# Keys normalised in place during the expert loop, each head's slice brought by a DMA

**Trace summary.** The page is one execution under the profiler, slowest core; times in us unless marked ns, Lnnn a source line. Parts: engine busy times, 40 slices in busy tenths (PEclk is TensorE's granted clock), DMA queues, the critical chain, the costliest instruction groups (busy, mean ns, idle before and its releaser), DMA issues.

```text
span 594.9 us, 10188 instructions
## 1 busy us (share of the span) xinstructions
PE 564.7 (95%) x3116; PEld 475.5 (80%) x3116; DVE 452.1 (76%) x897; ACT 316.9 (53%) x694; POOL 312.1 (52%) x307
## 2 busy tenths in 40 slices
PE   6999999999999999986999999999999999888996
PEld 3798788888888888875888888878888888777885
DVE  3877587888778887667788888888888888955544
ACT  3856434334343343355666666766666777563432
POOL 4444365766656755215556666656677777630000
PEclk9997999999999999999899999999999999999998
DMA  7700322121121210000122222111111111110002
GB/s 226 289 2 1 86 101 79 62 88 53 61 85 56 88 53 0 0 10 18 37 81 79 79 79 79 62 33 54 54 53 53 53 46 44 36 37 19 0 1 71
DMA packets 24853, 35.82 MB, mean 60 GB/s; under 512 B 3100, under 2 KB 20060, under 8 KB 24572
## 3 DMA queue, kind: packets, MB, share of 16 engines
q1 hardware_dynamic: 24828, 35.51, 18.3%
HBM read 25.93 MB, written 1.18 MB: 46 GB/s over the span
## 4 chain that ended last, share of the span: by engine, by line
PE 90%; DVE 3%; ACT 3%; issue 2%; DMA 1%; POOL 1%; SPq 0%; DVEq 0%; ACTq 0%
PE bank L276 25%; PE bank L277 25%; PE bank L278 24%; PE bank L1381 5%; PE bank L1355 2%; PE bank L1338 2%; PE bank L1177 1%; PE bank L1311 1%; PE bank L1205 1%; PE bank L1317 1%; ACT kraw L600 1%; PE bank L1183 1%; DMA ctxT<-in_ctxT 1%; PE bank L1231 1%; ACT A L608 0%
## 5 line engine op out<-in xcount | busy, mean ns | idle before, releaser
L717 ACT ACTIVATE Pm<-bank,nbias,qsc 128x256 f32<-128x256 f32 x128 | 72.5, 585 | 59.1 <-DVE nbias L1043 59.1
L529 POOL TENSOR_TENSOR Pm<-Pm,prec 128x512 f32<-128x512 f32 x64 | 66.7, 1042 | 53.3 <-DVE prec L1048 53.3
L655 ACT ACTIVATE hidhi<-hid 128x512 fp32r<-128x512 f32 x48 | 30.3, 632 | 117.4 <-DVE hid L959 98.1
L464 POOL TENSOR_TENSOR wlo<-wraw,whi 128x768 fp32r<-128x768 f32 x24 | 44.1, 1840 | 71.9 <-ACT whi L661 71.9
L955 DVE TENSOR_TENSOR act<-act,CE 128x512 f32<-128x512 f32 x48 | 65.2, 1358 | 18.1 <-ACT act L649 18.1
L276 PE MATMUL bank<-XThi,wlo 128*128 128x512 f32 x192 | 75.0, 390 | 0.0
L278 PE MATMUL bank<-XTlo,whi 128*128 128x512 f32 x192 | 74.7, 389 | 0.0
L277 PE MATMUL bank<-XThi,whi 128*128 128x512 f32 x192 | 74.7, 389 | 0.0
L1039 DVE TENSOR_REDUCE smax<-bank 128x2 f32<-128x512 f32 x64 | 43.7, 682 | 11.4 <-PE bank L278 11.4
L523 POOL TENSOR_TENSOR qsc<-qss,mhalf 128x4 f32<-128x4 f32 x32 | 32.3, 1010 | 36.9 <-DVE qss L1035 36.9
L476 POOL TENSOR_TENSOR ksq<-kraw 128x512 f32 (+1 forms) x32 | 44.2, 1381 | 14.2 <-DVE kss L839 9.5
(11 more groups left out here) (192 smaller groups left out, 1667.9 us busy)
## 6 DMA issues: line engine op xcount, KB each, us to landing
wraw<-in_moe SPq DMA_DIRECT2D x24, 384.0 KB, 3.0
wqraw<-in_wq SPq DMA_DIRECT2D x32, 128.0 KB, 2.1
phhi<-PHhi SPq DMA_DIRECT2D x32, 128.0 KB, 2.0
phlo<-PHlo SPq DMA_DIRECT2D x32, 128.0 KB, 2.1
CE<-combine SPq DMA_DIRECT2D x7, 512.0 KB
wo<-in_wo SPq DMA_DIRECT2D x1, 2048.0 KB, 13.7
wff<-in_wff SPq DMA_DIRECT2D x10, 192.0 KB, 2.6
x<-in_x SPq DMA_DIRECT2D x2, 512.0 KB, 5.9
```

The source lines that it names most:

```text
L464: nc.gpsimd.tensor_tensor(wlo[t][:], wraw[t][:], f32(whi[t][:]), ALU.subtract).then_inc(w_lo, 1)
L529: nc.gpsimd.tensor_tensor(pm, pm, prec[par][:, b, :].unsqueeze(2).broadcast_to([P, 2, SEQ]), ALU.mult).then_inc(s_norm, 1)
L717: act_(Pm[par][:, b, i, :], bank[4 + b][:, tile_cols(i, SEQ)], ACT.Exp, bias=nbias[:, b, i:i + 1], scale=qsc[par][:, 2 * b + i:2 * b + i + ...
```

**Timings so far.**

| what | value |
|---|---|
| profiled execution, its own time / span | 596.7 us / 594.9 us |
| mean granted TensorE clock | 0.988 of full speed |
| busy in the span: TensorE, DVE, ACT, POOL | 95%, 76%, 53%, 52% |
| 110 to 290 us: TensorE, DVE, ACT, POOL busy | 172.63, 137.99, 74.01, 98.68 us of 180 |
| 420 to 530 us: TensorE, DVE, ACT, POOL busy | 104.21, 96.15, 74.35, 76.27 us of 110 |
| chain that ended last | TensorE 90% of the span |

**Computes.**

```python
x = x + tanh(g_xattn[0]) * L0_xattn(layernorm(x), ctx)
x = x + tanh(g_ffn[0])   * L0_ffn(layernorm(x))          # 32 experts, top 8
x = x + tanh(g_xattn[1]) * L1_xattn(layernorm(x), ctx)   # 16 heads of 128
x = x + tanh(g_ffn[1])   * L1_ffn(layernorm(x))

def L1_xattn(hidden, ctx):
    q = (hidden @ Wq).reshape(B, Sq, H, D)
    k = (ctx @ Wk).reshape(B, Skv, H, D)
    v = (ctx @ Wv).reshape(B, Skv, H, D)
    q, k = rmsnorm(q, gq), rmsnorm(k, gk)   # x * rsqrt(mean(x*x) + eps) * g
    attn = softmax(einsum('bqhd,bkhd->bhqk', q, k) / sqrt(D))
    return einsum('bhqk,bkhd->bqhd', attn, v).reshape(B, Sq, H*D) @ Wo
```

**Change tried.** Each rk part is followed on POOL by a product that normalises the four heads of kraw in place (key_norm), in the expert loop and just ahead of and behind it. In the head loop POOL's product into kn is gone; SyncE issues a DMA from kraw to kn instead, behind the load of the query weights and ahead of the loads of the output product. keys_T waits for that DMA.

```diff
+            def load_kn(n, H, N):
+                if isinstance(N, int) and N == 0:
+                    sp.wait_ge(k_normed, 4 * TILES)
+                else:
+                    sp.wait_ge(k_turned, N)
+                sp.dma_start(kn[:], kraw[:, H * HTILES:(H + 1) * HTILES, bass.ts(n, HD)]).then_inc(kn_ld, 16)
...
                     load_wq(n2, N2)
+                    load_kn(n2, ahead(n, h, 2)[1], N2)
...
             load_wq(0, 0)
+            load_kn(0, 0, 0)
             load_wq(1, 1)
+            load_kn(1, 0, 1)
...
+            def key_norm(m, c, done):
+
+                apart(pool, const, 4)
+                pool.wait_ge(k_scaled, done)
+                kv = kraw[:, bass.ds(m, 1), c * 512:(c + 1) * 512].rearrange("p a (h d) -> p (a h) d", d=HD)
+                r = rk[:, bass.ds(m, 1), c * 4:(c + 1) * 4].rearrange("p a b -> p (a b)")
+                nc.gpsimd.tensor_tensor(kv, kv, r.unsqueeze(2).broadcast_to([P, 4, HD]), ALU.mult).then_inc(k_normed, 1)
...
                             key_scale(*((m + 1, c - 1) if c else (m, 3)))
+                            key_norm(*((m + 1, c - 1, (m + 1) * 4 + c) if c else (m, 3, (m + 1) * 4)))
...
                     key_scale(0, c - 1)
+                    key_norm(0, c - 1, c)
...
             key_scale(TILES - 1, 3)
-
-            def norm_keys(n, H, N):
-
-                nc.gpsimd.tensor_tensor(
-                    kn[:], kraw[:, H * HTILES:(H + 1) * HTILES, bass.ts(n, HD)],
-                    rk[:, H * HTILES:(H + 1) * HTILES, bass.ds(n, 1)].broadcast_to([P, HTILES, HD]),
-                    ALU.mult).then_inc(kn_ok, 1)
-
-            pool.wait_ge(k_scaled, 4 * TILES)
-            pool.wait_ge(down, 2 * EXPERT_TILES)
-            norm_keys(0, 0, 0)
+            key_norm(TILES - 1, 3, 4 * TILES)
...
                 softmax_norm(N, par, 0)
-                if at is None or at + 2 <= LAST:
-                    pool.wait_ge(k_turned, N + 2)
-                    norm_keys(*ahead(n, h, 2))
...
             query_scale(0, 0)
-            pool.wait_ge(k_turned, 1)
-            norm_keys(1, 0, 1)
...
             def keys_T(N):
-                pe.wait_ge(kn_ok, N + 1)
+                pe.wait_ge(kn_ld, 16 * (N + 1))
```

More of the change, by code:

```diff
@@ L253, in flamingo @@
         ph_ld = sem("ph_ld")
-        kn_ok = sem("kn_ok"); k_turned = sem("k_turned"); k_hi = sem("k_hi"); k_lo = sem("k_lo")
+        k_normed = sem("k_normed"); kn_ld = sem("kn_ld"); k_turned = sem("k_turned"); k_hi = sem("k_hi"); k_lo = sem("k_lo")
         q_mm = sem("q_mm"); q_hi = sem("q_hi"); q_lo = sem("q_lo"); q_sq = sem("q_sq")
```

**Estimate beforehand.** It took TensorE to bound both the expert loop and the head loop. 595.0 us less 0.5 plus 0.3 gave about 594.8 us; it predicted 594.7 us, range 591.5 to 598.5 us.

**Outcome.** New time over old: 1.021, so slower.

The changed kernel takes 609.08 us (median, 608.63 to 609.53), the kernel before 596.47 us in the same runs: ratio 1.021, 95% interval 1.0169 to 1.025. It is about 12.6 us slower, where about 0 was forecast; the profiled execution has a span of 606.8 us against 594.9 us.

The account below looks back on a forecast made before the run.

Parts of the forecast that it names:

- Products off TensorE's path in the head loop, gain 0.5 us: Head loop: removing 32 products, 33.7 us of POOL, mostly lengthens POOL's wait for prec; TensorE regains 0.5 us.
- the wait for prec: Head loop: POOL already idles 48.1 us until DVE has prec, and a shorter POOL queue mostly lengthens this.
- The DMA lands in time: Head loop: one 256 KB transfer per head, estimated 3 to 4 us against about 7.6 us, issued one head ahead.
- The two engines hold each other up: Expert loop: POOL's ksq and DVE's act by CE slow each other; products take 1.05 to 1.4 us each.
- A DVE step delayed by 1 to 2 us is hidden by 3.8 us of slack, so the loop costs 0 to 0.5 us: Expert loop: hidlo is ready 3.8 us before TensorE reads it, so delays cost only 0 to 0.5 us.
- POOL's 80 us and DVE's 42 us of idle time: Expert loop: POOL gets 34 to 45 us more with about 80 us idle; DVE has 42 us idle in 180.
- The other side: only where two key parts fall in one tile, 1 us in each group, 602 us: Expert loop: delays exceed 3.8 us, TensorE loses 1 us in each of seven groups, 602 us; slower overall given 0.19.

**Why the prediction was wrong.**

**What happened.** The main cause is that the product on POOL and DVE's act by CE, which both read two operands from SBUF, hold each other up in every expert tile that has one, and that the ring through DVE, ScalarE and POOL had almost nothing to spare. The ring goes from act by CE (the activation times the experts' weights, CE) over hid (the hidden values), hidhi and whi (the high halves of these and of an expert's weights) to wlo (the weights' low half), and back over POOL's squares of the keys and DVE's sums of them, which stand ahead of the next act by CE in DVE's order. Before, while TensorE's lead over it was still growing, it took 24.25 us for a group of three expert tiles, against TensorE's 24.48 us; now a group takes 27.0 us. The lead of about 4 us (before, TensorE came for a wlo 4.1 us after it was done) is gone after two groups, and from then on TensorE waits; 7 x 2.5 - 4 = 13.5 us, and the loop ended 13.6 us later. With the products of the expert loop left out and the rest of the change kept, the kernel took 595.41 us against 596.55 us before. With each product replaced by an operation that occupied POOL as long (1.384 us against 1.392 us on average) but streamed almost nothing, it took 595.37 us against 596.68 us. So a product's length of POOL's time is free there, and the streaming is what the 12.6 us pay for. With a third more of POOL's time (three operations on a few elements, 1.88 us together) the kernel took 2.6 us longer than before, so POOL's room was not large either. With products in the first two tiles of a group alone, POOL waited 1.41 to 2.82 us for ScalarE's whi ahead of each wlo, and a tile still took 8.64 us: there DVE's delay sets the pace, not POOL's own.

The Trainium skill, page "SBUF — State Buffer", section "Who interferes with whom", says that a VectorE instruction with two inputs in SBUF contends with a GpSimd instruction that reads SBUF, and the summary of that page of the Trainium skill that the later one blocks until the earlier is through. The trace agrees for the product: it ran from 191.95 to 193.37 us, act by CE began at 192.38 us and ended at 193.91 us, 0.54 us after it, where it needs 0.69 us by itself. The product had begun while hidlo, which reads two operands from SBUF too, ran until 192.47 us, and took 1.42 us in place of 1.05 us. The trace does not agree for the power on 4 elements, which reads SBUF as well: it ran from 198.67 to 200.23 us, and act by CE took its usual 0.68 us from 199.28 us on; there the measurement decides. The same section of the Trainium skill lets a VectorE instruction with one SBUF input pass, and here hid, one of whose inputs is in PSUM, took its usual 0.69 us in the middle of POOL's squares.

**Products off TensorE's path in the head loop, gain 0.5 us.** The path was right: 33.7 us of POOL work went, and POOL's wait for DVE's sums of the squared queries grew from 35.3 to 64.7 us instead (the wait for prec, which had been named, went from 48.1 to 49.3 us). The gain isn't shown: from its fourth step on the head loop takes 224.1 us before and after. With the head loop's half of the change alone the kernel took 1.1 us less, of which the granted clock of those runs would make about 0.9 us (an estimate, from their means of 0.9899 and, before, 0.9884).

**The DMA lands in time.** Right: 2.7 us to landing, estimated at 3 to 4 us, and no wait of TensorE for it shows.

**The two engines hold each other up.** Right, and of about the size named: act by CE behind hidlo went from 0.69 to 1.53 us, and a product took up to 1.42 us in the loop, against 1.05 us in the head loop before.

**A DVE step delayed by 1 to 2 us is hidden by 3.8 us of slack, so the loop costs 0 to 0.5 us.** This is the step that failed. It took the slack between hidlo and the matmuls that wait for it as if each tile had it anew. It is a lead, a stock that was filled once: each group drew 2.5 us from it. What had to be compared was the time of a tile on the ring with TensorE's 8.16 us. The ring's tiles before, 7.79, 8.05 and 8.64 us, add up to the same 24.48 us as TensorE's three, as a ring with a full lead goes at TensorE's pace; its own 24.25 us left 0.2 us, and about 0.85 us more in each of the first two tiles could not be absorbed. POOL's 80 us and DVE's 42 us of idle time were no reserve either: in the expert loop they were waits within the ring (from 110 to 258 us POOL waited 50.8 us for whi, DVE 14.4 us for hidhi and 10.8 us for act), and DVE's busy time between 110 and 258 us stayed at 113.7 us (113.9 before) while the loop ran slower.

**The other side: only where two key parts fall in one tile, 1 us in each group, 602 us.** The direction was right, the place only in part, and the size was not. With products in the third tile alone a group took 25.3 us and the kernel 598.04 us; with products in the first two tiles alone, one per tile, 25.9 us and 601.75 us; with both 27.0 us. Singly, each draws on the lead first, and together they have only one lead to draw on, so the losses do not add up in the time, while they do in the group (0.84 + 1.45 = 2.29 of 2.5 us). In the third tile POOL itself ran out: from the start of one wlo at 187.55 us to that of the next at 197.31 us it had no wait for another engine, with squares of 1.49 us and products of 1.42 us that each took longer for meeting DVE. With powers in place of the products POOL had no such wait in this tile either, and took 8.71 us for it (177.94 to 186.65 us).

**TensorE's clock** was granted in full in the expert loop before and after (1.00), and is no part of the loss there.

**What to carry to other kernels.**

In a software pipeline, slack at one buffer is a lead that is spent once; a cost that recurs in every turn has to be set against the spare time per turn of the ring that carries the dependences, and that time is read where the lead still grows, as a ring with a full lead has the bottleneck's period whatever it could do. Idle time of an engine is no room if the new operation streams from SBUF beside a two-input operation of DVE on that ring: ask what the neighbour is doing at that moment, not how busy the engine is. To tell occupation from a hold-up, put an operation of the same length that moves almost no data in its place, without moving any buffer. And before a small gain is put down to a change, compare the granted clocks of the two sets of runs.

**What was not expected of the hardware.**

Moving the expert loop's buffers by 32 bytes, by a scratch buffer ahead of them, slowed TensorE's matmuls there from 0.227 to 0.233 us each at full granted clock (1.00) and with no wait: 599.51 us against 594.98 us before, where the same kernel with the scratch elsewhere took 595.37 us against 596.68 us. Which of the moved operands does it wasn't tried.

A power on 4 elements per partition took POOL 1.0 us alone and 1.56 us when DVE's hidlo and act by CE ran beside it, so here an operation that moves almost nothing was longer beside DVE, while act by CE beside it was not (0.68 us).
